# Gathers split over two tiles, and GpSimd's reciprocal deviations without drains

### Which function is being tuned?

```python
def reference(x, ctx_4096, g_xattn, g_ffn, ...):
    x = x + jnp.tanh(g_xattn[0]) * xattn(layernorm(x), ctx_4096, ...)
    return x + jnp.tanh(g_ffn[0]) * ffn(layernorm(x), ...)

def xattn(text, features, Wq, bq, Wk, bk):
    Q, K = text @ Wq.T + bq, features @ Wk.T + bk
    return softmax(Q @ K.T / sqrt(2048)) @ features

def ffn(h, Wq, Wr, aux_keys, aux_values, Wvd, Wvu, Wu1, bu1, Wu2, bu2, gate_w1, gate_bias, log_rel):
    query = h @ Wq.T                                       # 64 wide
    scores = (query @ Wr.T) @ (aux_keys @ Wr.T).T / sqrt(48) + log_rel
    _, top_idx = top_k(scores, 8)
    w = softmax(query . aux_keys[top_idx] / sqrt(64) + log_rel[top_idx])
    aux_out = (w @ aux_values[top_idx]) @ Wvd.T @ Wvu.T
    log_var = log1p(var(h))
    learned = gelu(h @ Wu1.T + bu1) @ Wu2.T + bu2
    u = clip(0.5 * log_var / mean(log_var) + 2.5 * sigmoid(learned), 0, 5)
    return h + gate(u) * aux_out
```

### What was edited?

The gathers of tile t-1 are issued three in GpSimd's tile t and five in its tile t+1, behind the second deviation there. The slots are therefore weighed and summed later: dot products (`slot_dots`) of tile t-2 go to the end of VectorE's tile, and `slot_exp`, `slot_weigh` and `slot_sum` of tile t-3 to the next tile's start. On GpSimd a deviation is now a single power: epsilon and the division by the width are applied by ScalarE (first deviation) and VectorE (second), the separate mean product is gone, and the drains inside the tile are gone. The wait for the top 8 and for the freed slot rows moves ahead of `keep_att`. `ve1`, `ve2` become pairs of 128x1 tiles; `issued`, `mv` and `inv_d` are dropped.

```diff
+            "row_sum", "squares", "var_eps", "rstd1", "neg_scores", "exp", "att", "att_turned", "att_hi", "att_lo",
             "var1", "rstd2", "query", "q_turned", "q_hi", "q_lo", "hidden", "routed", "slots",
             "square", "inner", "tanh", "hw", "learned",
             "kept_att", "kept_stats", "poly", "cov_sum", "half_bias", "ready", "logged", "log_summed", "all_summed", "unit",
@@ -1321,26 +1319,29 @@
                 act.activation(plain[:], plain[:], ACT.Copy, accum_out=rsum[u][:]).then_inc(S["row_sum"], 1)
 
             def squares(t, u):
-                act.wait_ge(S["mean"], t + 1)
-                act.activation(plain[:], plain[:], ACT.Square, bias=mv[u][:, 0:1], scale=-1.0,
+                act.wait_ge(S["row_sum"], t + 1)
+
+                act.activation(plain[:], plain[:], ACT.Square, bias=rsum[u][:, 0:1], scale=-float(D),
                                accum_out=rsq[u][:]).then_inc(S["squares"], 1)
+                act.wait_ge(S["squares"], t + 1)
+                act.activation(ve1[u][:], rsq[u][:], ACT.Identity, bias=keep["eps"][:, 0:1],
+                               scale=VAR_SCALE).then_inc(S["var_eps"], 1)
 
             def tile(t, u, slots=True, last=False):
                 if last:
                     act.wait_ge(S["squares"], t + 1)
                     act.wait_ge(keep["wvu_in"], 16)
                     act.activation(keep["wvu_out"][0], f32(keep["wvu_out"][1]), ACT.Copy).then_inc(keep["wvu_hi"], 1)
+                if slots:
+                    slot_exp(act, keep, t - 3, keep["weight_sums"][:, bass.ds(t - 3, 1)])
+                    slot_weigh(act, keep, t - 3, 1 - u)
                 late_square(t - 1)
                 late_q_hi(t - 1)
                 late_poly(t - 1)
                 if not last:
                     x_hi(t + 1, 1 - u, 0)
                     x_hi(t + 1, 1 - u, 1)
-                if slots:
-                    slot_exp(act, keep, t - 2, keep["weight_sums"][:, bass.ds(t - 2, 1)])
                 soft(t)
-                if slots:
-                    slot_weigh(act, keep, t - 2, u)
                 if not last:
                     x_hi(t + 1, 1 - u, 2)
                     x_hi(t + 1, 1 - u, 3)
...
@@ -1372,14 +1374,16 @@
             squares(1, 1)
             att_hi(0)
             tile(1, 1, slots=False)
-            for u in range(2):
-                tile(2 + u, u)
+            tile(2, 0, slots=False)
+            tile(3, 1)
             with act.Fori(2, PAIRS - 1) as j:
                 for u in range(2):
                     tile(2 * j + u, u)
             tile(TILES - 2, 0)
             tile(TILES - 1, 1, last=True)
             t = TILES - 1
+            slot_exp(act, keep, t - 2, keep["weight_sums"][:, t - 2:t - 1])
+            slot_weigh(act, keep, t - 2, u)
...
@@ -1395,25 +1399,18 @@
 
         @block.gpsimd
         def _(pool):
-            def power(out, in_, tmp):
-                pool.tensor_tensor(tmp, in_, keep["eps"][:], ALU.add)
-                pool.drain()
-                return pool.tensor_tensor(out, tmp, keep["minus_half"][:], ALU.pow)
-
-            def first_mean(t, u):
-                pool.wait_ge(S["row_sum"], t + 1)
-                pool.tensor_tensor(mv[u][:, 0:1], rsum[u][:], keep["inv_d"][:], ALU.mult).then_inc(S["mean"], 1)
+            def power(out, in_):
+                return pool.tensor_tensor(out, in_, keep["minus_half"][:], ALU.pow)
 
             def first_rstd(t, u):
-                pool.wait_ge(S["squares"], t + 1)
-                pool.tensor_tensor(mv[u][:, 1:2], rsq[u][:], keep["inv_d"][:], ALU.mult)
-                pool.drain()
-                power(rstd1[u][:], mv[u][:, 1:2], ve1[:]).then_inc(S["rstd1"], 1)
+                pool.wait_ge(S["var_eps"], t + 1)
+                power(rstd1[u][:], ve1[u][:]).then_inc(S["rstd1"], 1)
+
+            def second_rstd(t, u):
+                pool.wait_ge(S["var1"], t + 1)
+                power(st2[u][:, 2:3], ve2[u][:]).then_inc(S["rstd2"], 1)
 
             def late(t, u):
-                pool.drain()
-                pool.wait_ge(S["var1"], t + 1)
-                power(st2[u][:, 2:3], st2[u][:, 1:2], ve[:]).then_inc(S["rstd2"], 1)
                 pool.wait_ge(S["hidden"], t + 1)
                 if not (isinstance(t, int) and t == 0):
                     pool.wait_ge(S["learned"], t)
@@ -1422,11 +1419,6 @@
                 pool.tensor_tensor(act1, act1, hid, ALU.mult).then_inc(S["inner"], 1)
 
             def gather(t, u, ks):
-                if ks[0] == 0:
-                    pool.drain()
-                    pool.wait_ge(S["slots"], t + 1)
-                    past(pool, keep["z_out"], t - 1)
-                    pool.tensor_tensor(issued[:], keep["eps"][:], keep["eps"][:], ALU.mult)
                 for k in ks:
                     pool.indirect_dma_start(keep["slot_rows"][u][:, k * ROW:(k + 1) * ROW], None, scr["table"][:, :],
                                             bass.IndirectOffsetOnAxis(ap=picked[u][:, k:k + 1], axis=0)
@@ -1437,8 +1429,11 @@
                 pool.tensor_copy(keep["stats"][:, bass.ds(t, 1), :].rearrange("p o n -> p (o n)"),
                                  st2[u][:]).then_inc(S["kept_stats"], 1)
 
-            def keep_att(t, u):
+            def keep_att(t, u, chosen=True):
                 pool.wait_ge(S["att"], t + 1)
+                if chosen:
+                    pool.wait_ge(S["slots"], t)
+                    past(pool, keep["z_out"], t - 2)
                 pool.tensor_copy(keep["att"][:, bass.ds(t, 1), :].rearrange("p o n -> p (o n)"),
                                  att2[u][:, 0:NCTX]).then_inc(S["kept_att"], 1)
 
@@ -1453,33 +1448,30 @@
                 pool.tensor_scalar(keep["f_att"][:], keep["f_x"][:], tgx[:, 0:1], None, ALU.mult)
 
             weights["gpsimd"](pool)
+            pool.memset(keep["eps"][:], EPS).then_inc(S["kept_stats"], 1)
+            pool.drain()
             pool.memset(keep["minus_half"][:], -0.5)
-            pool.drain()
-            pool.memset(keep["inv_d"][:], 1.0 / D)
             pool.drain()
             pool.memset(f32(cw2[NCTX:P, :]), 0.0).then_inc(S["cw_padded"], 1)
             pool.drain()
 
-            pool.memset(keep["eps"][:], EPS).then_inc(S["kept_stats"], 1)
-            pool.drain()
-            def tile(t, u):
+            def tile(t, u, rest=True):
+                second_rstd(t - 1, 1 - u)
+                if rest:
+                    gather(t - 2, u, range(EARLY, TOPK))
                 late(t - 1, 1 - u)
                 keep_att(t, u)
-                gather(t - 1, 1 - u, range(4))
-                first_mean(t + 1, 1 - u)
-                gather(t - 1, 1 - u, range(4, TOPK))
+                gather(t - 1, 1 - u, range(EARLY))
                 late_keep(t - 1, 1 - u)
                 first_rstd(t + 1, 1 - u)
 
-            first_mean(0, 0)
             first_rstd(0, 0)
-            first_mean(1, 1)
             first_rstd(1, 1)
 
             pool.wait_ge(S["c_sum"], 1)
-            keep_att(0, 0)
+            keep_att(0, 0, chosen=False)
             pool.wait_ge(keep["table_in"], 48)
-            tile(1, 1)
+            tile(1, 1, rest=False)
             for u in range(2):
                 tile(2 + u, u)
             with pool.Fori(2, PAIRS - 1) as j:
@@ -1487,18 +1479,20 @@
                     tile(2 * j + u, u)
             tile(TILES - 2, 0)
             t, u = TILES - 1, 1
+            second_rstd(t - 1, 1 - u)
+            gather(t - 2, u, range(EARLY, TOPK))
             late(t - 1, 1 - u)
             keep_att(t, u)
             late_keep(t - 1, 1 - u)
-            pool.drain()
-            pool.wait_ge(S["var1"], t + 1)
-            power(st2[u][:, 2:3], st2[u][:, 1:2], ve[:]).then_inc(S["rstd2"], 1)
+            second_rstd(t, u)
             pool.drain()
             pool.wait_ge(S["query"], t + 1)
             pool.tensor_copy(keep["stats"][:, t, 0:3], st2[u][:, 0:3]).then_inc(S["kept_stats"], 1)
             pool.drain()
             scales()
             gather(t - 1, 1 - u, range(TOPK))
+            pool.wait_ge(S["slots"], t + 1)
+            pool.wait_ge(keep["z_out"], t - 1)
             gather(t, u, range(TOPK))
...
         @block.vector
@@ -1520,7 +1514,8 @@
             def soft_scores(t, u, batch):
                 dve.wait_ge(S["rstd1"], t + 1)
                 dve.tensor_scalar(nscale[:], rstd1[u][:], -ATT_SCALE, None, ALU.mult)
-                dve.tensor_copy(mvk[u][:], mv[u][:])
+                dve.tensor_scalar(mvk[u][:, 0:1], rsum[u][:], 1.0 / D, None, ALU.mult)
+                dve.tensor_scalar(mvk[u][:, 1:2], rsq[u][:], VAR_SCALE, None, ALU.mult)
                 dve.drain()
                 dve.wait_ge(S["b_sum"], t + 1)
 
@@ -1554,7 +1549,9 @@
 
                 dve.tensor_tensor_reduce(junk, psB[u][:, NCTX:2 * NCTX], att2[u][:, 0:NCTX],
                                          keep["cov_scale"][:, 0:1], mvk[u][:, 1:2],
```

(41 more changed lines are left out.)

### What did one profiled run look like?

The page is one execution under the profiler, slowest core; times in us unless marked ns, Lnnn a source line. Parts: engine busy times, 40 slices in busy tenths (PEclk is TensorE's granted clock), DMA queues, the critical chain, the costliest instruction groups (busy, mean ns, idle before and its releaser), DMA issues. The chain is left out here.

```text
span 1364.6 us, 18931 instructions
## 1 busy us (share of the span) xinstructions
PE 1055.8 (77%) x6326; PEld 1002.5 (73%) x6326; DVE 811.3 (59%) x1847; ACT 622.7 (46%) x1133; POOL 443.2 (32%) x642
## 2 busy tenths in 40 slices
PE   7999999998677657775776667765776677089997
PEld 6999999898677657775776667765776677068886
DVE  5886446574556446654664456544664566378885
ACT  4546774543344334543453344433453344155553
POOL 0041000003445544454444443544445445400000
PEclk9999999999788887887788878887888788599999
DMA  7566577849754563353345533446335333869999
GB/s 228 155 203 211 201 303 266 263 129 247 194 147 107 143 165 85 91 133 115 85 132 141 142 85 85 114 138 163 85 102 146 91 85 86 286 250 376 410 405 383
DMA packets 123486, 244.67 MB, mean 179 GB/s; under 512 B 53554, under 2 KB 74578, under 8 KB 109396
## 3 DMA queue, kind: packets, MB, share of 16 engines
q1 hardware_dynamic: 101364, 181.07, 43.9%
q0 software_dynamic: 12864, 29.51, 8.4%
q10 hardware_dynamic: 9216, 33.56, 6.2%
HBM read 199.53 MB, written 55.18 MB: 187 GB/s over the span
## 5 line engine op out<-in xcount | busy, mean ns | idle before, releaser
L58 PE MATMUL tk_bank<-b_weights,k_turned 128*128 128x384 f32 (+2 forms) x1056 | 378.2, 358 | 4.9 <-DMA b_weights<-scratch_b 3.5
L59 PE MATMUL tk_bank<-b_weights,k_turned 128*128 128x384 f32 (+2 forms) x1056 | 368.0, 348 | 0.0
L60 PE MATMUL tk_bank<-b_weights,k_turned 128*128 128x384 f32 (+2 forms) x1056 | 366.2, 347 | 0.0
L58 PEld LDWEIGHTS tk_bank<-b_weights,k_turned 128*128 128x128 f32 x1056 | 226.8, 215 | 9.1 <-issue 5.2
L59 PEld LDWEIGHTS tk_bank<-b_weights,k_turned 128*128 128x128 f32 x1056 | 225.7, 214 | 1.5
L60 PEld LDWEIGHTS tk_bank<-b_weights,k_turned 128*128 128x128 f32 x1056 | 224.2, 212 | 0.0
L1193 PE MATMUL tk_bank<-k_ident,k_mu_all 128*128 128x128 f32 x32 | 14.9, 464 | 242.7 <-DVE k_mu_all L1566 242.7
L1507 DVE STREAM_TRANSPOSE tk_bank<-k_rows 128x512 f32<-128x512 f32 x128 | 135.7, 1063 | 100.3 <-DMA k_rows<-in_x_dram 100.0
L1193 PEld LDWEIGHTS tk_bank<-k_ident,k_mu_all 128*128 128x128 f32 x32 | 5.7, 180 | 250.7 <-DVE k_mu_all L1566 250.4
L1299 ACT ACTIVATE k_rows<-k_rows 128x512 f32<-128x512 f32 x32 | 20.2, 630 | 315.1 <-DVE k_rows L1570 313.0
L1431 POOL DMA_INDIRECT b_slot_rows<-scratch_table,tk_picked x128 | 129.1, 1008 | 38.7 <-issue 38.7
(11 more groups left out here) (267 smaller groups left out, 2438.5 us busy)
## 6 DMA issues: line engine op xcount, KB each, us to landing
k_rows<-in_x_dram SPq DMA_DIRECT2D x40, 1024.0 KB, 5.6
k_rows<-in_x_dram SPq DMA_DIRECT2D x128, 256.0 KB, 5.7
late_x<-in_x_dram SPq DMA_DIRECT2D x24, 1024.0 KB, 8.6
out_dram<-late_x ACTq DMA_DIRECT2D x48, 512.0 KB, 14.0
k_rows<-in_Wq_dram SPq DMA_DIRECT2D x16, 1024.0 KB, 5.3
k_rows<-in_Wk_dram SPq DMA_DIRECT2D x9, 1024.0 KB, 4.8
out_dram<-k_rows ACTq DMA_DIRECT2D x16, 512.0 KB, 11.2
k_rows<-in_Wk_dram SPq DMA_DIRECT2D x28, 256.0 KB, 5.4
```

Source lines behind the costliest of these rows:

```text
L58: pe.matmul(out, lh, rh, start=start, stop=False, skip_group_check=skip)
L59: pe.matmul(out, lh, rl, start=False, stop=False, skip_group_check=skip)
L60: return pe.matmul(out, ll, rh, start=False, stop=stop, skip_group_check=skip)
```

### How long did it take before?

| | before |
|---|---|
| time, median of 3 runs | 1359.58 us (1358.52 to 1365.71) |
| profiled execution, its own time | 1366.38 us |
| profiled execution, span | 1364.6 us |
| PE busy | 1055.8 us, 77% |
| DVE busy | 811.3 us, 59% |
| ACT busy | 622.7 us, 46% |
| POOL busy | 443.2 us, 32% |
| mean granted TensorE clock | 0.876 |

### What did the forecast say?

GpSimd's drain behind eight gathers bounded the token block, then VectorE's round would: a tile of 27.5 us falls to 21.5 to 22. 1359.6 - 168 (30 tiles at 5.6 us) + 2 (tail) = about 1193 us, range 1165 to 1235.

### What happened to the run time?

Faster: a run takes 10.6% less time than it did.

| | before | after |
|---|---|---|
| time, median | 1362.64 us (1358.52 to 1367.35, 4 runs) | 1217.95 us (1215.60 to 1220.13, 4 runs) |
| ratio, 95% interval | | 0.8937 [0.8898, 0.8976] |
| span of the profiled execution | 1364.6 us | 1216.6 us |
| mean granted TensorE clock over the span | 0.876 | 0.960 |

The kernel became 144.7 us faster; 166 us were forecast. In the trace the query's transpose (TensorE) starts a tile's late part. Before, it ran at 372.70 and, 27 tiles later, at 1116.38: 27.54 us a tile. After, it ran at 379.50 and, 26 tiles later, at 970.33: 22.72 us a tile. Thirty tiles at 4.82 us are 144.6 us: the whole difference lies in the token block.

What follows compares the result with a forecast made beforehand.

Steps and rivals of the forecast that it cites:

- main cause: Token block, GpSimd: the drain behind eight gathers delays late scaling; without it, 474.8 instead of 481.4, 6.6 us less.
- one term: VectorE's tile: some exposure to the five gathers now run at a tile's start, ahead of the hidden products; no separate size.
- VectorE could scale and did not: Token block: VectorE has the next blocks at 473.79 but scales only at 481.39; GpSimd's drain lasts from 475.89 to 479.41.
- A power without a drain follows at once: GpSimd's tile: the late-scaling power comes first, undrained, so late scaling directly follows the first transpose, at 474.8.
- Only three gathers ahead of the power: GpSimd's tile: only three gathers, issued long before, precede the late-scaling power; no separate size given.
- The next limit: VectorE's round: 11.6 us to the blocks' issue, 8.2 us for the blocks, 1.05 us for one transpose: 20.9 us.
- less half a microsecond: VectorE's round: the sum of the slots replaces the dot products before the scores, removing about half a microsecond.
- a small operation: Added to VectorE's round: a small operation with its drain; no separate size given.
- a product: Added to VectorE's round: one more product; no separate size given.

### Why was the prediction right in its main cause and mis-sized one term?

The main cause of the measured outcome is GpSimd's path from the last gather to the second deviation. The forecast was 1193 us, the measurement 1218.0 us, from 1362.6 us before. Of the 144.7 us of gain, the drain behind the gathers is 84 us: with eight gathers in their own tile the kernel took 1304.8 us with one drain and 1220.4 us without. Another 47 us are the small products and their drains around the powers: put back on top of that one drain they took it from 1304.8 to 1352.2 us. About 9 us are the rest, net: slot work moved on VectorE and ScalarE, the mean product dropped, and whatever the higher TensorE clock (0.96 against 0.81 in the token block) gave; these were not told apart. Moving five of the eight gathers into the next tile is worth nothing in this kernel (1218.0 against 1220.4 us).

- *VectorE could scale and did not, as GpSimd stood in a drain behind eight gathers.* Right: the drain held until the gathers' transfers were over. But the step put the whole lateness down to that drain. It lasted 3.5 us of the 5.8 us from the last gather to the late scaling in the traced tile of the kernel before; another 1.95 us behind it were small operations, their drains and the two powers (479.41 to 481.36). With one power alone behind the drain that is 0.55 us, and putting the products and their drains back cost 47 us.
- *A power without a drain follows at once.* Right, even with all eight gathers just issued: the two powers started 0.2 and 0.7 us after the eighth gather's issue ended.
- *Only three gathers ahead of the power matter for that.* Not borne out. With all eight ahead of it the power came later by their issue time only, and VectorE waited about 2 us for it (50.9 us over 26 tiles), which was paid back inside its first addition of the slots: 0.68 us there, and 3.0 to 3.4 us in the kernel after.
- *The next limit is VectorE's round to the issue of the next blocks, their landing, and one transpose.* Right: 13.45 + 7.82 + 0.97 = 22.24 us in a tile after.
- *From late scaling to the issue of the next blocks VectorE takes 11.6 us, less half a microsecond, plus a small operation, a product and some exposure to the five gathers ahead of the hidden products; the tile comes to 21.5 to 22 us.* Without the landing (8.2 us) and the transpose (1.05 us) that is a round of 12.2 to 12.7 us. It measured 13.45 us in the traced tile and 13.7 us in the mean of 26 tiles. The term for the exposure was mis-sized, and it carries the miss from 1193 to 1218 us. GpSimd's two hidden products (1.29 us each) now start just as VectorE adds the slots, and that addition stood still until they were done: medians of 3.0 and 3.4 us instead of 0.67. With the products moved ahead of the five gathers the addition took 0.68 us, the round 11.4 us, the tile 20.5 us and the kernel 1152.8 us. The collision thus cost 65 us.
- *The distance to the forecast.* It is partly luck. The collision cost 65 us and the miss is 25 us. Without the collision the round is 11.3 us in the mean, about 1 us below the 12.2 to 12.7 us forecast: the small operation and the extra product cost next to nothing (11.6 - 0.5 is 11.1). What was allowed for them covered part of the collision, and without it the kernel ran below the range of 1165 to 1235 us.

The Trainium skill, page "SBUF — State Buffer", section "Who interferes with whom", says that a VectorE instruction with two inputs in SBUF contends with a GpSimd instruction that reads SBUF. The traces agree: the additions that stood still read two SBUF operands. The first addition ended 0.56 us behind the second product in all 28 tiles in which it was long; with one drain put back it was the last addition, 0.16 us behind. A transpose, with one input, that ran beside a product (starts at 793.40 and 793.64, with all eight gathers in their tile and no drain) took its usual 1.09 us.

I read the waits of the trace before and asked what the moved work would wait for. I did not ask what it would run beside. Both lists were in the diff: five gathers put between the late scaling and GpSimd's products, which start 4.84 us behind it after (787.85 to 792.69) and started 1.42 us behind it before (453.91 to 455.33), and VectorE's first addition moved to 4.5 us behind it (792.38).

### What carries over to other kernels?

On GpSimd, do not put a drain between an indirect DMA and a value that another engine waits for: here it held until the gathers' transfers were over, while a power without it started at once. Move the arithmetic that needs the drain to an engine that is waiting anyway, and issue the one remaining operation first. When an operation is moved on GpSimd, lay its new start beside VectorE's operations with two SBUF inputs: here the collision showed as a long instruction and not as a wait, so compare the mean duration of each line before and after. A split that brings nothing may be hiding a gain behind a new collision: here the same split of the gathers, three and five, was worth 68 us once two products stood ahead of it (1220.4 to 1152.8 us).

### What did the runs show of the hardware that was not expected?

- A drain behind indirect DMAs lasted until their transfers were over. The traces of four kernels have such a drain, 120 in all; in 119 of them the operation behind it began 0.8 to 1.7 us after the last packet of the gathers' queue had ended, and once 2.5 us after. What fills that last microsecond stays open, and so does whether the drain waits for the data or for work of GpSimd that ends with it. Its length follows the transfers and not the number of gathers. From 400 to 900 us its mean was 2.1 us with three gathers, whose issue had ended 3.5 us before it; it was 2.8 us and 3.3 us with eight just issued, and 3.8 us in the kernel before. In the tiles that also load the next batch's tables (`tk_cw_stack`) a drain behind eight gathers took 5.5 to 7.4 us. The next drain, with no gather in between, cost 0.24 us or less.
- GpSimd's plain operations, the power included, don't wait for gathers in flight. With eight gathers and no drain the copy began in the same hundredth of a microsecond in which the eighth gather's issue ended (790.94), and in all 30 tiles the power for the late scaling began before the gathers' last packet had ended, by 1.4 us in the median.
- The start times in the profile do not tell who loses a collision. VectorE lost where its record starts first: with one drain and three gathers the last addition of the slots, 0.29 us long when alone, starts at 788.64, and GpSimd's product at 788.90; the addition ran until 791.59, past both products:

```profile
788.64 2.95 DVE L1043 TENSOR_TENSOR k_z<-k_rows 128x128 f32 x1 [0.19 <-issue]
...
788.90 1.29 POOL L1418 TENSOR_TENSOR k_rows<-k_rows,c_wu 128x512 f32<-128x512 f32 x1
790.14 1.29 POOL L1420 TENSOR_TENSOR k_rows<-k_rows 128x512 f32<-128x512 f32 x1
```

The Trainium skill, page "SBUF — State Buffer", section "SBUF: two separate sides", says that whichever of the two starts first holds the shared ports for its whole instruction. By start times as the profile records them, these rows differ from that, and it is the measurement that counts here. GpSimd's products never grew in the kernel after (1.27 to 1.31 us over the span); all of the cost fell on VectorE there. But the cost can fall on GpSimd. With all eight gathers in their tile and no drain, one subtraction of VectorE with two SBUF operands starts 0.16 us ahead of GpSimd's product near the end of the token block; it took its usual 2.28 us, and the product 3.27 us instead of 1.29:

```profile
998.76 2.28 DVE L1754 TENSOR_TENSOR wvu_part<-wvu_part 128x2048 fp32r<-128x2048 f32 x1
...
998.92 3.27 POOL L1417 TENSOR_TENSOR k_rows<-k_rows,c_wu 128x512 f32<-128x512 f32 x1 [1.37 <-DVE k_rows L1567]
```

These rows fit the rule. A difference between the two cases is that this product had stood waiting for VectorE, and the other one came right behind a gather's issue; whether that decides it is not shown.
